# Context attention of a two-block latent stack: how many turned groups ScalarE copies ahead of the next row's first exponential

**Profiler page.** The page is one execution under the profiler, slowest core; times in us unless marked ns, Lnnn a source line. Parts: engine busy times, 40 slices in busy tenths (PEclk is TensorE's granted clock), DMA queues, the critical chain, the costliest instruction groups (busy, mean ns, idle before and its releaser), DMA issues.

```text
span 1441.1 us, 24089 instructions
## 1 busy us (share of the span) xinstructions
PE 1381.0 (96%) x8863; PEld 1146.6 (80%) x8870; DVE 990.5 (69%) x1551; ACT 632.5 (44%) x1321; POOL 684.1 (47%) x460
## 2 busy tenths in 40 slices
PE   7999899999999999799999999999999999998998
PEld 4677678778877787599999999999787887766886
DVE  4546666678668888477777778777545778956555
ACT  3534443353333323366666666666433555431000
POOL 3342467768747676404413422500364665625663
PEclk9999999999999999799999999999999999999999
DMA  4121223223232221000000000100132222212331
GB/s 143 58 62 46 66 73 96 88 73 95 88 134 92 88 92 55 24 25 1 25 24 0 24 24 0 44 10 1 37 97 70 76 74 74 76 50 73 96 91 69
DMA packets 30883, 87.66 MB, mean 61 GB/s; under 512 B 3408, under 2 KB 3536, under 8 KB 30544
## 3 DMA queue, kind: packets, MB, share of 16 engines
q1 hardware_dynamic: 30800, 86.53, 19.0%
HBM read 85.46 MB, written 1.05 MB: 60 GB/s over the span
## 4 chain that ended last, share of the span: by engine, by line
PE 74%; DVE 11%; ACT 8%; issue 5%; POOL 1%; DMA 0%; ACTq 0%; DVEq 0%; POOLq 0%
PE psum L829 22%; PE psum L831 21%; PE psum L830 21%; DVE part_max L2447 4%; PE psum L1333 3%; ACT expo L1853 2%; ACT expo_t L1860 2%; ACT expo L1848 2%; PE psum L857 2%; PE psum L865 1%; DVE expo_t L2050 1%; DVE sq_sum L2677 1%; PE psum L1529 1%; PE psum L1516 0%; PE psum L1052 0%
## 5 line engine op out<-in xcount | busy, mean ns | idle before, releaser
L638 POOL TENSOR_SCALAR wpair<-landing 128x1024 fp32r<-128x1024 f32 (+3 forms) x116 | 111.1, 958 | 399.7 <-PE psum L831 282.3
L641 POOL TENSOR_TENSOR wpair<-landing,wpair 128x1024 fp32r<-128x1024 f32 (+3 forms) x116 | 247.6, 2134 | 9.7
L829 PE MATMUL psum<-xn,wpair 128*128 128x512 f32 (+1 forms) x552 | 213.9, 387 | 3.5 <-POOL wpair L641 2.3
L830 PE MATMUL psum<-xn,wpair 128*128 128x512 f32 (+1 forms) x552 | 209.1, 379 | 0.0
L831 PE MATMUL psum<-xn,wpair 128*128 128x512 f32 (+1 forms) x552 | 208.6, 378 | 0.0
L2050 DVE TENSOR_TENSOR expo_t<-psum,expo_t 128x512 fp32r<-128x512 f32 (+1 forms) x224 | 143.6, 651 | 77.1 <-ACT expo_t L1860 75.0
L1860 ACT CAST expo_t<-psum 128x512 fp32r<-128x512 f32 (+1 forms) x224 | 124.2, 563 | 120.8 <-PE psum L1333 120.0
L829 PE MATMUL psum<-expo_t,kv_pair 128*128 128x256 f32 (+1 forms) x416 | 133.7, 321 | 4.1 <-DVE expo_t L2050 4.1
L1333 PE MATMUL psum<-const,expo 128*128 128x128 f32 (+1 forms) x832 | 127.6, 273 | 5.0 <-DVE kv_t L2050 4.3
L2447 DVE TENSOR_REDUCE part_max<-psum 128x1 f32<-128x804 f32 x128 | 122.6, 986 | 11.9 <-PE psum L831 10.2
L829 PEld LDWEIGHTS psum<-xn,wpair 128*128 128x128 f32 x552 | 104.4, 189 | 28.2 <-issue 3.1
(11 more groups left out here) (310 smaller groups left out, 3333.9 us busy)
## 6 DMA issues: line engine op xcount, KB each, us to landing
landing<-in_weights SPq DMA_DIRECT2D x75, 512.0 KB, 3.5
landing<-in_weights SPq DMA_DIRECT2D x89, 256.0 KB, 2.6
kv<-in_ctx SPq DMA_DIRECT2D x8, 832.0 KB, 4.4
landing<-in_weights SPq DMA_DIRECT2D x16, 384.0 KB, 3.0
landing<-in_weights SPq DMA_DIRECT2D x15, 320.0 KB, 2.8
rope_k<-in_rope_k SPq DMA_DIRECT2D x1, 1664.0 KB, 7.1
const<-in_constants SPq DMA_DIRECT2D x1, 1184.0 KB, 8.7
x<-in_x SPq DMA_DIRECT2D x4, 256.0 KB, 4.1
```

The costliest lines, as they stand in the source:

```text
L638: pool.tensor_scalar(wpair[:, slot, 0, 0:width], landing[:, slot, 0:width], 1.0, 1.0, ALU.mult, ALU.mult).then_inc(chunk_high, 1)
L641: pool.tensor_tensor(wpair[:, slot, 1, 0:width], landing[:, slot, 0:width], wpair[:, slot, 0, 0:width].bitcast(F32), ALU.subtract).then_in ...
L829: pe.matmul(out, w(0), act(0), start=start, stop=False)
L830: pe.matmul(out, w(0), act(1), start=False, stop=False)
```

**Old kernel.**

- time, median of 3 (lowest to highest): 1439.83 us (1439.5 to 1446.65)
- profiled execution, its own time: 1442.9 us
- its span: 1441.1 us
- TensorE busy: 1381.0 us (96%)
- VectorE busy: 990.5 us (69%)
- ScalarE busy: 632.5 us (44%)
- GpSimd busy: 684.1 us (47%)
- granted TensorE clock, mean: 0.99 of full speed
- chain that ended last, by engine: PE 74%, DVE 11%, ACT 8%, issue 5%

**Task.**

```python
x, ctx_512 = ...                                   # (8, 64, 512), (8, 1601, 128)
...
scores = jnp.einsum('bhsr,bhlr->bhsl', q_r, k_r)   # (8, 16, 64, 1601)
attn = jax.nn.softmax(scores, axis=-1)
ctx_c = jnp.einsum('bhsl,bld->bhsd', attn, kv_r)   # (8, 16, 64, 128)
...
```

**Patch.** In units with `k % 4` other than 0 that turn keys (`batch is not None`), that is k = 1 and 2 of every pass and k = 5 and 6 of the first three, ScalarE's program takes two turned groups before step 0 of `exps` of the next unit's second row, and before it took one. One group fewer is taken after step 2. The programs of the other engines are the same.

```diff
@@ ScalarE, units(i, last) @@
                         after = (i, k + 1) if k < 7 else None if last else (i + 1, 0)
+                        ahead = 2 if batch is not None and k % 4 else 1
                         for step in range(3):
-                            turned_in(1)
+                            turned_in(ahead if step == 0 else 1)
                             if second_row is not None:
                                 exps(*second_row, step)
-                        turned_in(count - 3)
+                        turned_in(count - ahead - 2)
```

**Forecast.** TensorE, 96% busy, was taken to set the pace. Removing its waits in 14 units, 7 × 0.54 + 7 × 0.51 = 7.3 us, gave 1439.8 - 7.3 = 1432.5 us, range 1430.3 to 1437.0.

**Outcome.** The kernel needs nearly the same time, 0.46% less.

| | before | after |
|---|---|---|
| time, median of 7 (lowest to highest) | 1441.8 us (1439.5 to 1446.65) | 1435.05 us (1433.76 to 1438.02) |
| profiled execution, its own time | 1442.9 us | 1435.65 us |
| its span | 1441.1 us | 1433.9 us |
| TensorE busy | 1381.0 us | 1378.8 us |
| granted TensorE clock | 0.99 | 0.99 |

The ratio is 0.9954, with a 95% interval of 0.9942 to 0.9966: 6.6 us less, between 4.9 and 8.4. (The kernel before was timed four more times beside the change, which is why its median is not that of the first table.)

The account below looks back on a forecast made before the run.

Parts of the forecast that it names:

- The copy fits into ScalarE's idle time: Context attention, 14 units: ScalarE, free at about 733.79, copies (0.57 us) while idle; exponential 0.1 to 0.2 us later, TensorE's 0.58 wait goes.
- The strongest way to a slower kernel: Exponential late by a whole copy, 0.57 us, paid by TensorE at next scores in 14 units: 1447.8 us; slower 0.04.
- A unit gains its mean wait: TensorE's waits for keys and exponentials groups' low parts: 7 × 0.54 + 7 × 0.51 = 7.3 us less.
- The gain is carried on: Next row's maximum, released by TensorE 0.17 us after the previous work, moves up with it, keeping the 7.3 us.
- The maximum on VectorE may catch half of the gain: Partial gain, the row's maximum on VectorE catching half: about 1436 us; called likelier than the slower case, no chance given.

**Why the prediction came out right, and which of its steps missed.**

The prediction was 1432.5 us, 7.3 us less than before; measured were 1435.05 us and 6.6 us less (ratio 0.9954, interval 0.9942 to 0.9966). The forecast counted from 1439.8 us, and beside the change the kernel before took 1441.8; 7.3 us less than that is 1434.5.

The main cause is the forecast one. A unit is 256 of a batch's 1024 query rows, and the change acts in 14 of them (k = 1 and 2 of four passes, 5 and 6 of three). There ScalarE now copies two turned (transposed) groups, not one, out of their PSUM banks before the next row's first exponential; TensorE's waits for such a bank fall from 4.3 and 4.1 us to 0.2 and 0.2 us, and the 14 units become 9.65 us shorter. Six other units become 4.30 us longer, so that 5.35 us are left in the context attention. The other 1.3 us of the measured 6.6 lie where nothing was changed. That the result comes near the forecast in size is therefore partly luck: a gain per unit that was put too low, a loss that was put at nothing, and those 1.3 us.

- **The copy fits into ScalarE's idle time, and the exponential starts 0.1 to 0.2 us later.** Right in kind, and cheaper still. The exponential started 1.15 us after the keys' turning began before and 1.16 us after it now. The forecast counted a copy at its recorded length, 0.57 us, but two copies one behind the other started 0.48 us apart, and so the second was out of the way just as the row's maximum was ready (732.51 us, exponential at 732.57). VectorE's subtraction came 0.68 us earlier, against 0.6 forecast. The strongest way to a slower kernel, an exponential late by 0.57 us in 14 units, did not occur anywhere.
- **A unit gains its mean wait, 0.54 or 0.51 us, together 7.3 us.** Too small. Units gained 0.67 to 0.71 us, 9.65 us together. The idle column counts from a matmul's modelled end; from start to start, the last product before the wait began at 735.57 and the next group at 736.42, 0.85 us apart before, and 0.17 us after the change (733.97 and 734.14). The difference, 0.68 us, is what a wait costs. The prediction's mean was taken over 8 waits of each kind besides, of which one, short, does not belong to the changed units (it is the 0.2 us that stays); the mean of the other seven is 0.58 and 0.55 us, 8.0 us together.
- **The gain is carried on, since the next row's maximum is released by TensorE.** This step failed for the units behind. It holds inside the unit, where the maximum indeed moved by 0.68 us with TensorE. It does not hold for the units k = 3 and 7 of the first three passes, which became 0.63 to 0.92 us longer, 4.30 us together. There VectorE subtracts the queries' high part from the queries, both in SBUF, while GpSimd adds over the 13 tiles of the next context. The subtraction (0.41 to 0.53 us elsewhere) ended 0.28 us after GpSimd's add with and without the change, took 2.01 to 2.55 us where it had taken 1.19 to 1.64, and TensorE, which needs its result for the next scores, waited (3.5 us in six waits).
- **What held it back.** GpSimd starts from a load of the next context that waits for the last keys turned, at the start of the units k = 2 and 6. The gain of the units k = 1 and 5 moves that load (in the unit followed here it was issued 2.28 us earlier), the gain of k = 2 and 6 does not, and is lost one unit later. Runs showed this: with only k = 1 and 5 changed, the units took 4.70 us less in all; with only k = 2 and 6 changed, 0.61 us less; with both, 5.35. With GpSimd's add issued in four pieces and the whole change, 10.33 us less and a time of 1432.42 us (0.9934), though GpSimd's work had become longer. The same pieces without the change bring 0.89 us.
- **The maximum on VectorE may catch half of the gain (about 1436 us).** The size of this partial case was near and its engine also, but not its mechanism: it was not the maximum but the subtraction of the queries, and what was caught was not half of each gain but that of k = 2 and 6 in the first three passes (4.10 us gained there, 4.30 lost one unit later), while k = 1 and 5 kept theirs.

The trace of the kernel before showed the danger: a subtraction of 128 × 256 that took 1.19 to 1.64 us in six units and 0.41 to 0.53 in all others. It was on no wait of TensorE worth listing, and so was not among the rows that were read.

The Trainium skill has the rule for this, in SBUF — State Buffer, section Who interferes with whom: a VectorE instruction with two inputs from SBUF contends with a GpSimd instruction that reads SBUF. Its section SBUF: two separate sides says that whichever of the two starts first has the shared pair of ports for its whole instruction, and that the other is blocked and not slowed. The runs agree: the subtraction ended 0.28 us after an add of 3.76 us, and with the add in pieces it took 0.55 us, ended 0.28 us after the second piece and was over 1.87 us before the last. The section Who interferes with whom also says that a VectorE instruction with at most one input from SBUF does not contend, outside the modes that use both ports; the subtraction of the exponentials' low part, which reads one input from PSUM, took 0.69 us beside GpSimd's add and 0.69 without it.

**What to carry to other kernels.**

A wait that is taken away on one engine moves all engines up except those whose start hangs on an event before it: ask of every engine that works beside the changed stretch what releases it, and whether that lies in front of the gain or behind it. Look for instructions that take longer in some places than in others with the same shape, even where nobody waits for them yet: they mark where an earlier arrival will be lost. Where a long GpSimd instruction holds a VectorE instruction with two inputs from SBUF that another engine waits for, try it in pieces, even at some cost to GpSimd itself: here that brought 4.98 us with the change, and 0.89 us without it, where hardly anyone waited.

**What the runs showed of the hardware.**

VectorE's subtraction with both inputs in SBUF was not finished beside a GpSimd add that was under way: it ended 0.28 to 0.29 us after the add in all six units of the kernels before and after, and 0.28 us after the piece that ran when the add was issued in four. It is recorded as one long instruction (up to 2.55 us for a work of 0.41), not as idle time, so VectorE looks busier: 994.6 us after the change against 990.5 before, for the same instructions.

Cutting GpSimd's add from one instruction into four made it 0.64 us longer (4.40 against 3.76 us). Part of this is, it seems, the subtraction that now runs in between: in the one add of this stretch with no subtraction of queries beside it, at 601 us, the pieces took 4.14 us and the single add 3.70.

A wait of TensorE that the idle column gives as 0.58 us cost 0.68 us from start to start, and 0.69 us in the length of the unit. Copies of 128 × 512 that ScalarE runs one behind the other are recorded as 0.59 us long and start 0.48 us apart.
